# Ordering a graph's edges by source: a bitonic merge over partitions in place of scatters

### What does this kernel compute?

```python
def layernorm_relu(x): ...                      # before each layer, h below
# 0: edge MLP
x = x + h + segment_sum(mlp(h[src], h[dst], edge_attr), dst)
# 1: first attention, 4 heads, with the exact maximum of each node
e = elu(s_src[src] + s_tgt[tgt], 0.2)
m = segment_max(e, tgt)
ex = exp(e - m[tgt])
x = x + segment_sum((ex / segment_sum(ex, tgt)[tgt])[:, :, None] * xp[src], tgt)
# 2: second attention, 8 heads, no maximum
e = left[src] + right[dst]
w = exp(where(e >= 0, e, 0.2 * e))
x = x + segment_sum(emb[src] * (w / segment_sum(w, dst)[dst])[:, :, None], dst) + bias
# 3: relations (16 types): row is src, col is dst
msg = sum(where(type == r, h[dst] @ weights[r], 0) for r in range(16))
x = x + (h @ w_self.T).at[src].add(msg)
```

### Which lines change?

The scatters, the padding of words to chunks, the lookups of places and the reading back through TensorE are gone. The rows are still sorted within the first loop, now with signs for their direction. In the second attention's loop, 128 sorted rows become one sorted sequence by a bitonic merge over partitions, one piece in each step of VectorE's program: 7 levels; level n has n exchanges with a partner row (SyncE copies the partner rows from tile to tile by DMA, and VectorE takes two instructions over 1024 words), one sign change, and 10 exchanges within the row. The sequence is written to DRAM, SyncE loads 220 blocks of 512 words from it, each with a start from a table, and VectorE decodes them `LOAD_WAIT` steps later. The relation loop then has one bin for a block and one addition in place of four. In the first attention, `g.iota` for the one-hot tiles and the weights `wgt` move from SBUF to PSUM, with one buffer each for `wgt` and `p_t` in place of two.

```diff
-CHUNK = 4
-DUMMIES = CHUNK - 1
-CHUNKS = (SORT_J + N_BINS * DUMMIES) // CHUNK
...
-KEY_BIT, INDEX_BIT, FLAG = 18, 2, 1
+KEY_BIT, INDEX_BIT = 18, 2
+LAST_WORD = 2.0 ** 127
+LEVELS = P.bit_length() - 1
+LOAD_WAIT = 30
...
+def exchange(v, s_ord, n, here, there, size, step, flip):
+    ge(v, s_ord, n)
+    if flip:
+        a, b = (w.rearrange("p (n s) -> p n s", s=size) for w in (here, there))
+        low, high, less, more = a[:, :, 0:step], a[:, :, size - 1:step - 1:-1], b[:, :, 0:step], b[:, :, step:size]
+    else:
+        a, b = (w.rearrange("p (n two s) -> p n two s", two=2, s=step) for w in (here, there))
+        low, high, less, more = a[:, :, 0, :], a[:, :, 1, :], b[:, :, 0, :], b[:, :, 1, :]
+    v.tensor_tensor(less, low, high, ALU.min)
+    yield
+    v.tensor_tensor(more, low, high, ALU.max).then_inc(s_ord, 1)
...
+def partners(far):
+    if 2 * far * far <= P:
+        return [(slice(to + at, P, 2 * far), slice(far - to + at, P, 2 * far)) for to in (0, far) for at in range(far)]
+    return [(slice(at + to, at + to + far), slice(at + far - to, at + 2 * far - to))
+            for at in range(0, P, 2 * far) for to in (0, far)]
+def merged_rows(v, g, s_mrg, s_swap, s_load):
+    here, there = g.words[:].bitcast(F32), g.words_in[:].bitcast(F32)
     scratch = g.H[:].rearrange("p a f -> p (a f)")
-    key, key_i, sums, part = (scratch[:, at * CHUNKS:(at + wide) * CHUNKS]
-                              for at, wide in ((0, 1), (1, 1), (2, LOOKUPS), (2 + LOOKUPS, LOOKUP)))
-    key_i, sums, part = (key_i.bitcast(I32), sums.rearrange("p (a c) -> p a c", c=CHUNKS),
-                         part.rearrange("p (a c) -> p a c", c=CHUNKS))
-    first = g.words[:, 0:CHUNKS * CHUNK].rearrange("p (c w) -> p c w", w=CHUNK)[:, :, 0]
-    ch = Chain(v, s_ord)
-    ch.n = n
-    ge(v, s_ord, n)
-    ch.do(v.tensor_single_scalar(key_i, first, KEY_BIT + 7, ALU.logical_shift_right))
-    ch.do(v.tensor_copy(key, key_i))
+    other, turned, loc_i = scratch[:, 0:WORDS], scratch[:, WORDS:2 * WORDS], scratch[:, 2 * WORDS:2 * WORDS + N_TILES]
+    n = swaps = 0
+    for level in range(1, LEVELS + 1):
+        for bit in range(level - 1, -1, -1):
+            if bit == level - 1:
+                own, far = g.sign[:, level:level + 1], g.less_sign[:, level:level + 1]
+            else:
+                own = far = g.turn_sign[:, bit:bit + 1]
+            yield
+            yield
+            swaps += len(partners(2 ** bit))
+            v.wait_ge(s_swap, 16 * swaps)
+            v.tensor_scalar(turned, other, far, None, ALU.mult).then_inc(s_mrg, 1)
+            n += 1
+            v.wait_ge(s_mrg, n)
+            v.scalar_tensor_tensor(there, here, own, turned, ALU.mult, ALU.min).then_inc(s_mrg, 1)
+            n += 1
+            here, there = there, here
+        yield
+        v.wait_ge(s_mrg, n)
+        v.tensor_scalar(there, here, g.sign[:, 0:1], None, ALU.mult).then_inc(s_mrg, 1)
+        n += 1
+        here, there = there, here
+        step = WORDS // 2
+        while step:
+            yield
+            for _ in exchange(v, s_mrg, n, here, there, WORDS, step, False):
+                pass
+            n += 1
+            here, there, step = there, here, step // 2
+    for _ in range(LOAD_WAIT):
+        yield
+    v.wait_ge(s_load, 16 * N_BLOCKS)
+    v.tensor_scalar(g.row_s[:], g.slots[:], INDEX_BIT, 0xFFFF, ALU.logical_shift_right, ALU.bitwise_and)
+    v.tensor_single_scalar(loc_i.bitcast(I32), g.slots[:], KEY_BIT, ALU.logical_shift_right).then_inc(s_mrg, 1)
     yield
-    for m in range(LOOKUPS):
-        bins = range(m * LOOKUP, min((m + 1) * LOOKUP, N_BINS + 1))
-        for a in bins:
-            ins = v.tensor_scalar(part[:, a - bins[0], :], key, float(a + 1), g.off[:, a:a + 1], ALU.is_equal, ALU.mult)
-            if a % 3 == 2:
-                yield
-        ch.do(ins)
-        ch.do(v.tensor_reduce(sums[:, m, :], part[:, 0:len(bins), :].rearrange("p a c -> p c a"), AX.X, ALU.add))
-        yield
-    ch.do(v.tensor_reduce(key, sums.rearrange("p a c -> p c a"), AX.X, ALU.add))
+    v.wait_ge(s_mrg, n + 1)
+    v.tensor_copy(g.loc_s[:], loc_i.bitcast(I32)).then_inc(s_mrg, 1)
     yield
-    ch.do(v.tensor_tensor(key, key, g.iota_blocks[:, 0:CHUNKS], ALU.add))
-    ch.do(v.tensor_tensor(g.pos_s[:], key, g.trash[:], ALU.min))
+    v.wait_ge(s_mrg, n + 2)
+    local = g.loc_s[:].rearrange("p (k t) -> p k t", t=TILES)
+    v.tensor_tensor(local, local, g.shift_s[:].unsqueeze(2).broadcast_to([P, N_BLOCKS, TILES]), ALU.add)
     yield
...
+def swap_rows(sp, g, s_mrg, s_out, s_swap, s_load, s_tick):
+    here, there = g.words, g.words_in
+    other = g.H[:].rearrange("p a f -> p (a f)")[:, 0:WORDS]
+    n = 0
+    for level in range(1, LEVELS + 1):
+        for bit in range(level - 1, -1, -1):
+            ge(sp, s_mrg, n)
+            for mine, far in partners(2 ** bit):
+                sp.dma_start(other[mine, :], here[far, :].bitcast(F32)).then_inc(s_swap, 16)
+            n += 2
+            here, there = there, here
+        n += 1 + WORDS.bit_length() - 1
+        if WORDS.bit_length() % 2:
+            here, there = there, here
+    sp.wait_ge(s_mrg, n)
+    sp.dma_start(g.words_dram.rearrange("(p f) -> p f", p=P), here[:]).then_inc(s_out, 16)
+    sp.wait_ge(s_out, 16)
+    def load(k, q, b):
+        tick(sp, s_tick)
+        start = sp.value_load(g.start_s[0:1, bass.ds(k, 1)], min_val=0, max_val=P * WORDS - BLOCK)
+        sp.dma_start(g.slots[:, bass.ds(k * TILES, TILES)],
+                     g.words_dram[bass.ds(start, BLOCK)].rearrange("(p t) -> p t", t=TILES)).then_inc(s_load, 16)
+    pipeline(sp, [(0, load)])
 HALVES = [slice(n * SORT_J // 2, (n + 1) * SORT_J // 2) for n in range(2)]
...
+            ch.do(v.tensor_scalar(g.words_in[:].bitcast(F32), g.words_in[:].bitcast(F32), g.sign[:, 0:1], None, ALU.mult))
             v.wait_ge(s_mm, 4)
-            chunk_places(v, ch, g, sort, turns[1])
+            block_tables(v, ch, g, sort, turns[1], g.bin_s, bins_f, first_s)
+            ch.do(v.tensor_scalar(g.shift_s[:], bins_f[:], float(-P), 1.0 - P, ALU.mult, ALU.add))
+            ch.do(v.tensor_single_scalar(sort.none[:], first_s[:], float(P * WORDS - BLOCK), ALU.min))
+            ch.do(v.tensor_copy(g.start_s[:], sort.none[0:1, :]))
         @block.tensor
...
-SHARES = {"n0": 0, "f0": 8, "n1": 52, "f1": 13, "n2": 57, "f2": 10, "n3": 0}
-SHARES["n3"] = CHUNKS - sum(SHARES.values())
-ENDS = [sum(list(SHARES.values())[:n]) for n in range(len(SHARES) + 1)]
-SCATTER = {phase: (ENDS[n], ENDS[n + 1]) for n, phase in enumerate(SHARES)}
...
-def scatter_by_source(gp, g, phase, s_sc):
-    for j in range(*SCATTER[phase]):
-        gp.indirect_dma_start(g.rec_s_dram, bass.IndirectOffsetOnAxis(g.pos_s[:, j:j + 1], axis=0),
-                              chunk(g, j), None).then_inc(s_sc, 16)
-def scattered(sp, phase, s_sc):
-    first, end = SCATTER[phase]
-    if end > first:
-        sp.wait_ge(s_sc, 16 * (end - first))
...
                 sp.dma_start(tables.rearrange("(a n) f -> n a f", a=N_BINS), src).then_inc(s_row, 16)
                 sp.wait_ge(s_row, 16)
-            scattered(sp, f"n{layer}", s_sc)
-            if layer == 3:
-                sp.dma_start(g.slots[:], slot_tiles(g.rec_s_dram)).then_inc(s_slot, 16)
...
-            def add_tiles(k, q, b):
-                v.wait_ge(s_sum, k + 1)
-                ge(v, s_acc, k)
-                tick(v, s_tick)
-                bins = tile_bins(nc, g, k)
-                for t in range(TILES):
-                    there = g.acc[:, bass.ds(bins[t], 1), 0:D]
-                    if t:
-                        v.wait_ge(s_part, (TILES - 1) * k + t)
-                    ins = v.tensor_tensor(there, there, p_sum[b % 2][:, t * D:(t + 1) * D].unsqueeze(1), ALU.add)
-                    if t < TILES - 1:
-                        ins.then_inc(s_part, 1)
-                ins.then_inc(s_acc, 1)
-            pipeline(v, [(0, make_hot), (1, add_tiles)])
+            pipeline(v, [(0, make_hot), (1, add_sum(v, g, g.bin_s, p_sum, D, 2, s_sum, s_acc, s_tick))])
...
         fade = c.sb("fade", [P, 2, 2, GROUP, H])
         fifth = c.sb("fifth", [P, 1])
-        p_t = [c.ps(f"t{b}") for b in range(2)]
+        p_t, p_iota, p_wgt = c.ps("t"), c.ps("iota"), c.ps("wgt")
+        wgt = p_wgt[:, 0:TILES * LANES].rearrange("p (t i h) -> p t i h", t=TILES, h=H)
+        iota = p_iota[:, 0:P]
         p_sum = [c.ps(f"sum{b}") for b in range(2)]
         p_e, p_loc, p_back = c.ps("e"), c.ps("loc"), c.ps("back")
         s_g, s_aim, s_tick = c.sems("g", WIDE), c.sems("aim", RING), c.sem("tick")
...
-                ge(act, s_msg, (n - 1) * GROUP)
-                act.activation(wgt[:, side(b)], less[:, side(b)], ACT.Exp)
+                ge(act, s_msg, n * GROUP)
+                act.activation(wgt, less[:, side(b)], ACT.Exp)
                 act.activation(group_rows(b)[:, :, :, W:ROW].rearrange("p i t h -> p t i h"),
```

(163 more changed lines are left out.)

23 lines of the change are left out of this document (3 added, 20 removed).

### What did one profiled run look like?

How to read it: one execution, slowest core, us unless ns; L and a number is a source line. 1 busy time by engine, 2 the same in 40 slices (tenths; PEclk the granted TensorE clock), 3 DMA queues, 4 the chain that set the end, 5 groups by cost and what they waited for, 6 DMA issues and landing times. The chain is left out here.

```text
span 5257.4 us, 82289 instructions
## 1 busy us (share of the span) xinstructions
PE 3649.9 (69%) x19819; PEld 2952.4 (56%) x19819; DVE 2533.8 (48%) x6758; ACT 1009.0 (19%) x3372; POOL 3836.2 (73%) x3818
## 2 busy tenths in 40 slices
PE   0799999999257787777734898889886444444442
PEld 0555555555156777777723888888873333333332
DVE  7466666555434565655653444444445333333332
ACT  0244444444111111111111222222212000000000
POOL 6577777776677777777737777777777577777775
PEclk9799999999555555555565555555558555555555
DMA  4344444442133344444301222222224211111116
GB/s 62 85 92 92 92 93 90 92 92 61 41 101 96 96 102 100 99 99 96 89 6 40 56 55 55 56 55 55 55 54 161 82 52 52 52 52 52 52 52 49
DMA packets 382673, 383.19 MB, mean 73 GB/s; under 512 B 251542, under 2 KB 279488, under 8 KB 379191
## 3 DMA queue, kind: packets, MB, share of 16 engines
q0 software_dynamic: 119616, 195.33, 17.1%
q1 hardware_dynamic: 262900, 186.30, 14.6%
HBM read 345.32 MB, written 36.01 MB: 73 GB/s over the span
## 5 line engine op out<-in xcount | busy, mean ns | idle before, releaser
L966 POOL DMA_INDIRECT gat_row<-tab,gat_index x880 | 938.3, 1066 | 269.0 <-issue 256.9
L966 POOL DMA_INDIRECT mlp_row<-tab,mlp_index x880 | 854.8, 971 | 269.2 <-issue 267.5
L966 POOL DMA_INDIRECT att_row<-tab,att_index x880 | 841.2, 956 | 268.0 <-issue 264.7
L966 POOL DMA_INDIRECT rel_row<-tab,rel_index x880 | 839.6, 954 | 268.0 <-issue 267.1
L1329 PE MATMUL rel_ps_sum<-rel_row,rel_hot 128*128 128x128 f32 x1760 | 450.7, 438 | 685.4 <-DMA rel_row<-tab,rel_index 369.0
L1329 PEld LDWEIGHTS rel_ps_sum<-rel_row,rel_hot 128*128 128x128 f32 x1760 | 391.7, 327 | 744.5 <-issue 341.0
L1353 DVE TENSOR_TENSOR acc<-acc,rel_ps_sum 128x128 f32 x880 | 252.5, 287 | 735.7 <-PE rel_ps_sum L1329 641.1
L1532 PE MATMUL gat_ps_sum<-gat_row,gat_hot 128*128 128x136 f32 x1760 | 457.3, 438 | 213.4 <-DVE gat_hot L1597 212.7
L1711 PE MATMUL att_ps_sum<-att_row,att_hot 128*128 128x136 f32 x1760 | 471.2, 448 | 124.6 <-DVE acc L1238 120.3
L1532 PEld LDWEIGHTS gat_ps_sum<-gat_row,gat_hot 128*128 128x128 f32 x1760 | 401.8, 324 | 224.8 <-DVE gat_hot L1597 171.7
L1711 PEld LDWEIGHTS att_ps_sum<-att_row,att_hot 128*128 128x128 f32 x1760 | 401.2, 324 | 208.7 <-DVE acc L1238 204.1
(11 more groups left out here) (270 smaller groups left out, 5789.3 us busy)
## 6 DMA issues: line engine op xcount, KB each, us to landing
mlp_aim<-in_dst SPq DMA_DIRECT2D x220, 256.0 KB
gat_aim<-in_dst SPq DMA_DIRECT2D x220, 256.0 KB, 3.5
mlp_row<-in_edge_attr SPq DMA_DIRECT2D x220, 128.0 KB
tab<-n_stage SPq DMA_DIRECT2D x25, 1024.0 KB, 4.0
mlp_row<-tab,mlp_index POOLq DMA_INDIRECT x880
gat_row<-tab,gat_index POOLq DMA_INDIRECT x880, 2.6
att_row<-tab,att_index POOLq DMA_INDIRECT x880
rel_row<-tab,rel_index POOLq DMA_INDIRECT x880
```

What stands on the lines that cost most here:

```text
L966: gp.indirect_dma_start(rows[n][b][:, t, :], None, tables[n], bass.IndirectOffsetOnAxis(index[b][:, n, t:t + 1], axis=0)).then_inc(s_g[b], 16)
```

### How long did it take before?

| what | value |
|---|---|
| the profiled execution's own time, its span | 5259.1 us, 5257.4 us |
| busy share: TensorE, VectorE, ScalarE, GpSimd | 69%, 48%, 19%, 73% |
| granted TensorE clock, mean | 0.646 |
| mean ns of one gather: MLP, first attention, second attention, relations | 971, 1066, 956, 954 |
| GpSimd idle between gathers, by loop (nearly all of it issue) | 269.2, 269.0, 268.0, 268.0 us |
| VectorE busy, 1460 to 2680 us (first attention) | 677.88 of 1220 us |
| VectorE busy, 2800 to 3980 us (second attention) | 490.99 of 1180 us |
| VectorE idle at the score of the second attention | 626.4 us, of it 620.9 for its gathered rows |

### What was expected?

GpSimd was taken to bound all four loops, and VectorE's layer norm or the scatters the phases between. Scatters, first attention's gathers and merge summed to 5256 - 113 - 70 + 35 = 5108 us, range 5045 to 5185.

### Did it help?

About level: a run takes 0.29% more time than it did.

The changed kernel takes 5269.23 us (median of 11 runs, 5266.81 to 5274.96); the kernel before, run beside it 11 times, takes 5254.14 us. The ratio is 1.0029, with a 95% interval of 1.002 to 1.0039: slower by 15 us, where 148 us faster was forecast.

What follows compares the result with a forecast made beforehand.

Steps and rivals of the forecast that it cites:

- GpSimd sets the pace of the loops: All four loops: GpSimd bounds them, idle between gathers for issue alone; a loop lasts 880 gathers plus about 0.305 us each.
- The scatters end last in the phases between the loops, and 113 us go with them: Phases between loops: scatters end after VectorE's layer norm in most; about 113 us of 269 us busy and issue gaps go.
- the 6 us allowed for: Node phases 1 and 2: some 6 us left for the barrier, so 34 and 44 us go.
- the 35 estimated: Ends of layers 0, 1 and 2, partly hidden scatters, with the turning of slots before the relation loop: 35 us more.
- PSUM operands shorten the first attention's gathers, which gives 70 us: First attention: PSUM operands bring the gather from 1066 ns near 971 to 990, giving 67 to 84 us; 70 taken.
- The merge costs 35 us, since VectorE waits 621 us for gathered rows anyway: Second attention: up to 182 us of VectorE work fits its 620.9 us wait; 35 us for longer gathers and short waits.
- short waits: Second attention: waits on the copies and loads, counted with longer gathers in one 35 us term.
- The relation loop stays on its pace: Relation loop: it stays on GpSimd's pace, with no term in the sum.
- The strongest way to slower: Merge: late partner copies and 220 loads hold VectorE in most of 133 steps, about 5400 us; chance of slower 0.05.

### Why was the prediction wrong?

The main cause of the outcome is a wait on SyncE's loads inside the second attention's loop. The 220 small loads of the merged sequence need 285 us, VectorE's program waits for all of them 150 us after the merge, and GpSimd, which sets the loop's pace, stands for 116 us. With the wait put off by 30 more steps and nothing else changed, the kernel took 5140.6 us against 5248.5 us of the kernel before: 2% faster in place of 0.3% slower. The second cause is that the merge's wide instructions lengthen the gathers of the same loop by 76 us: with these instructions narrowed to one or two columns as well, so that the merge is not computed, the kernel took 5075.8 us in one run.

Point by point:

- **GpSimd sets the pace of the loops.** Right. In every kernel whose second attention had no long wait, that loop was 880 gathers plus 268 us of issue, and every change of a gather's length showed in the whole time.
- **The scatters end last in the phases between the loops, and 113 us go with them.** Right in kind, and too small: 137.6 us went. The barrier needed 1.0 us after VectorE's last instruction and not the 6 us allowed for, in each of two phases, which is 10 us; the ends of the layers and the turning of the slots gave 50 us in place of the 35 estimated.
- **PSUM operands shorten the first attention's gathers, which gives 70 us.** Right; 59 us, the gather at 999 ns in place of 971 to 990. With that change alone the kernel took 57.6 us less than before. The single buffer for the scores does make TensorE wait (170.8 us in all), off the path.
- **The merge costs 35 us, since VectorE waits 621 us for gathered rows anyway.** This step failed: the loop lost 191 us, 116 by a wait and 76 by longer gathers. The argument counted VectorE's busy time against its idle time, and both terms of the loss lie elsewhere.
  - *The loads.* They were put under "short waits" without a sum. Each takes SyncE 1.30 us, of which 0.66 us is the reading of its start into a register: with starts worked out from the loop's counter the 220 loads took 141 us and the wait was gone (5160.7 us in one run). Against 30 steps of some 5 us, 285 us could not fit. VectorE runs its program in order, so a wait for a by-product of another layer stops the one-hot tiles, then TensorE, and when the ring of ten blocks is full, the gathers.
  - *The gathers.* The row sort in the MLP loop had left them at 971 ns, and this was carried over. There, the two halves of an exchange of 0.69 us stand in different steps, and no gather started during any of the 110 halves; in the merge they stand in one step, right before the one-hot tile, another instruction with two SBUF operands, and a gather started during each of the 70 second halves. It waits for the end of the last of the three: 1.70 us in place of 0.94. With the merge's arithmetic narrowed and its copies kept, the gather was at 951 ns in place of 1039. That spreading the halves over two steps would bring the merge back to 971 ns is an inference from these counts; it was not run.
- **The relation loop stays on its pace.** Nearly: it lost 16.9 us (gather 954 to 973 ns). The whole of it is in the gathers that started during the one-hot instruction, which has two SBUF operands: before, 175 of them took 9.1 us more than 0.945 us each; after, 203 took 25.9 us more, since the instruction now ran on for longer past their start (before, it was over within 0.2 us of the start for 147 of the 175; after, for 74 of the 203). That this shift comes from one addition for a block in place of four is read from the timelines alone. With the constant operand in PSUM, the gather was at 944 ns, below the kernel before too.
- **The strongest way to slower.** It was named as partner copies and loads that come too late for VectorE and hold it in most of the merge's steps, for 5400 us. The loads did come too late, in one wait behind the merge; the partner copies cost VectorE less than 15 us in all (13.1 us of idle time before the instructions that read them).

The timeline agrees for gathers that start under such instructions: the 70 that started during an exchange's second half ended 0.82 us (median) after the end of the VectorE instructions that ran on without a gap. A gather alone takes 0.945 us, so all but its first 0.12 us or so waits for that end. The timeline does not agree that the lock holds the other way as well: in the relation loop before, 198 one-hot instructions that started inside a gather took 0.69 us on average, and 18 that started outside one took 0.70 us.

Put together: 5257.4 - 137.6 - 59.2 + 191.2 + 16.9 - 2.9 = 5265.8 us, the profiled span. The last term is what the others leave; the 191.2 us are the wait of 116 and the 76 of the gathers.

### What carries over to other kernels?

Work hidden in another loop has to be sized on every engine that it touches, SyncE too: count the issues and the register reads (here 220 x 1.30 us), and set the distance to the wait from that sum and not from the idle time of the engine that waits. Where GpSimd's gathers set the pace, look at which VectorE instructions run when a gather starts: wide ones with two SBUF operands cost a gather nearly the whole time that their chain still runs, and those with one operand in PSUM nothing that could be measured (212 gathers in the relation loop, 132 in the first attention). A chain that starts and ends within one gather costs little: 0.97 us in place of 0.945 in the merge's first halves. Put a constant operand in PSUM where a bank is free, and keep such instructions apart from each other.

### What did the runs show of the hardware?

- A load with a start read from SBUF takes SyncE 1.30 us, one with a computed start 0.64 us; the issuing instruction itself shows 0.34 us (median) in both, and the load of the register 0.27 us.
- 512 KB of partner copies from SBUF to SBUF, 28 times, and 220 loads of 128 pieces of 16 bytes left GpSimd's gathers at 951 ns.
- In the first attention, 154 gathers that started during the message instruction with two SBUF operands took 74.3 us more than 0.945 us each; with the weights in PSUM, 132 such gathers took no more (-0.2 us in all).
- In the relation loop, 203 gathers that started during the one-hot instruction took 25.9 us more; with its constant operand in PSUM, 212 such gathers took no more (-0.3 us in all).
